# Value weights in halves of 512 columns, and five tiles at once, in the opening of a fused attention and feed-forward kernel

## The diff under test

- The value weights arrive as 16 halves of 512 columns, first the eight left halves (d_wva), then the eight right halves (d_wvb).
- A product of a tile with one half has one PSUM bank. Tiles 0 to 3 have a bank each for the left half and one for the right half, some of them used again; tile 4 is multiplied between them. From tile 5 on it goes tile by tile, as before.
- The drains of tiles 0 to 3 are by half (v_half_out), that of tile 4 and later ones by tile.
- Each of the x tiles 2 to 6 is released by a weight half of its own; tile 0 comes, and is normalised, in two halves.
- A key weight chunk is issued behind GpSimd's work on each of the tiles 5 to 12, instead of right behind the value weights.
- ScalarE runs one small Ln at its start.

```diff
@@ -151,6 +155,12 @@
         return xl15[:] if q == 15 else xlroll[:, q % 4, :]
 
     NP = 10
+    NV = NT + 4
+
+    def vbank(q, eh):
+        if q < 4:
+            return ((2, 3, 4, 5), (6, 7, 2, 3))[eh][q]
+        return 2 + 2 * ((q - 3) % 3) + eh
 
 
 
@@ -162,9 +172,19 @@
 
 
     def sync_program(e):
-        for q in range(NT):
+        e.dma_start(out=x_t[:, 0, 0:512], in_=x_h[0:128, 0:512]).then_inc(d_x[0], 16)
+        e.dma_start(out=x_t[:, 0, 512:1024], in_=x_h[0:128, 512:1024]).then_inc(d_x0b, 16)
+        for q in range(1, NT):
+            if q == 2:
+                e.wait_ge(d_wva[0], 16)
+            if q == 3:
+                e.wait_ge(d_wva[2], 16)
+            if q == 4:
+                e.wait_ge(d_wva[6], 16)
             if q == 5:
-                e.wait_ge(d_wv[6], 16)
+                e.wait_ge(d_wvb[2], 16)
+            if q == 6:
+                e.wait_ge(d_wvb[6], 16)
             e.dma_start(out=x_t[:, q, :], in_=x_h[q * 128:(q + 1) * 128, :]).then_inc(d_x[q], 16)
         for q in range(NP, NT):
             e.wait_ge(a_xl, q + 1)
@@ -204,9 +224,11 @@
         e.iota(rowi[:], pattern=[[0, 1]], channel_multiplier=1,
                allow_small_or_imprecise_dtypes=True).then_inc(g_iota, 1)
         for c in range(NCH):
-            e.dma_start(out=wv_bf[:, c, :], in_=wvT_h[c * 128:(c + 1) * 128, :]).then_inc(d_wv[c], 16)
+            e.dma_start(out=wv_bf[:, c, 0:512],
+                        in_=wvT_h[c * 128:(c + 1) * 128, 0:512]).then_inc(d_wva[c], 16)
         for c in range(NCH):
-            e.dma_start(out=wk_bf[:, c, :], in_=wkT_h[c * 128:(c + 1) * 128, :]).then_inc(d_wk, 16)
+            e.dma_start(out=wv_bf[:, c, 512:1024],
+                        in_=wvT_h[c * 128:(c + 1) * 128, 512:1024]).then_inc(d_wvb[c], 16)
         e.wait_ge(v_eye, 1)
         e.memset(colc[:], 0.0).then_inc(g_mz, 1)
         e.wait_ge(g_mz, 1)
@@ -216,7 +238,10 @@
             e.wait_ge(a_xl, q + 1)
             e.tensor_scalar(out=x_t[:, q, :], in0=x_t[:, q, :], scalar1=t1s[:, q:q + 1],
                             scalar2=nmr[:, q:q + 1], op0=ALU.mult, op1=ALU.add).then_inc(g_t1, 1)
-        e.wait_ge(p_vmm, NT)
+            if 5 <= q < 5 + NCH:
+                c = q - 5
+                e.dma_start(out=wk_bf[:, c, :], in_=wkT_h[c * 128:(c + 1) * 128, :]).then_inc(d_wk, 16)
+        e.wait_ge(p_vmm, NV)
         e.dma_start(out=abA[:].rearrange("p c h k -> p (c h k)"), in_=abp_h[0:128, :]).then_inc(d_ab, 16)
         e.dma_start(out=abB[:].rearrange("p c h k -> p (c h k)"), in_=abp_h[128:256, :]).then_inc(d_ab, 16)
         for q in range(NT):
@@ -311,27 +336,68 @@
 
     def tensor_program(e):
         e.wait_ge(v_eye, 1)
-        for q in range(3):
-            t_norm_transpose(e, q)
+        t_norm_transpose(e, 0)
+        e.wait_ge(v_lnTe, 1)
+        for c in range(2):
+            e.wait_ge(d_wva[c], 16)
+            t_values(e, 0, c, 0)
+        t_norm_transpose(e, 1)
+        e.wait_ge(v_lnTe, 2)
+        for c in range(2):
+            t_values(e, 1, c, 0)
+        for c in range(2, 6):
+            e.wait_ge(d_wva[c], 16)
+            for qt in range(2):
+                t_values(e, qt, c, 0)
+        t_norm_transpose(e, 2)
+        e.wait_ge(v_lnTe, 3)
+        for c in range(6):
+            t_values(e, 2, c, 0)
+        for c in range(6, NCH):
+            e.wait_ge(d_wva[c], 16)
+            for qt in range(3):
+                t_values(e, qt, c, 0)
+        t_norm_transpose(e, 3)
+        e.wait_ge(v_lnTe, 4)
         for c in range(NCH):
-            e.wait_ge(d_wv[c], 16)
-            for qt in range(3):
-                t_values(e, qt, c)
-        t_norm_transpose(e, 3)
-        for q in range(3, NT):
+            t_values(e, 3, c, 0)
+        for c in range(5):
+            e.wait_ge(d_wvb[c], 16)
+            for qt in range(4):
+                if c == 0 and qt >= 2:
+                    e.wait_ge(v_ve, qt - 1)
+                t_values(e, qt, c, 1)
+        t_norm_transpose(e, 4)
+        e.wait_ge(d_wvb[5], 16)
+        for qt in range(4):
+            t_values(e, qt, 5, 1)
+        e.wait_ge(v_lnTe, 5)
+        e.wait_ge(v_ve, 3)
+        for c in range(NCH):
+            t_values(e, 4, c, 0)
+        for c in range(6, NCH):
+            e.wait_ge(d_wvb[c], 16)
+            for qt in range(4):
+                t_values(e, qt, c, 1)
+        e.wait_ge(v_ve, 4)
+        for c in range(NCH):
+            t_values(e, 4, c, 1)
+        t_norm_transpose(e, 5)
+        for q in range(5, NT):
             if q + 1 < NP:
                 t_norm_transpose(e, q + 1)
             if q < NP:
                 e.wait_ge(v_lnTe, q + 1)
             else:
                 e.wait_ge(d_l1[q], 16)
-            e.wait_ge(v_ve, q - 2)
+            e.wait_ge(v_ve, 6 if q == 5 else q + 2)
             for c in range(NCH):
-                t_values(e, q, c)
+                for eh in range(2):
+                    t_values(e, q, c, eh)
         e.wait_ge(d_wk, 16 * NCH)
         for j in range(NCH):
             if j == 1:
-                e.wait_ge(v_ve, NT)
+                e.wait_ge(v_ve, NV)
             if j >= 2:
                 e.wait_ge(a_ke, j - 1)
             t_keys(e, 0, j, 2 * (j % 2))
@@ -372,28 +438,29 @@
                 t_p4(e, Bk, j)
 
 
-    def t_transpose(e, bk, src, done):
+    def t_transpose(e, bk, src, done, q):
         for c in range(NCH):
+            if q == 0 and c == 4:
+                e.wait_ge(a_xl, 1)
             po = bk * 1024 + c * 128
             i = e.transpose(PSb[:, po:po + 128], src[:, c * 128:c * 128 + 128], eye[:])
         i.then_inc(done, 1)
 
     def t_norm_transpose(e, q):
-        e.wait_ge(a_xl, q + 1)
+        if q == 0:
+            e.wait_ge(a_xh, 1)
+        else:
+            e.wait_ge(a_xl, q + 1)
         if q >= 2:
             e.wait_ge(v_lnTe, q - 1)
-        t_transpose(e, q % 2, xlroll[:, q % 4, :], p_lnT)
-
-    def t_values(e, qt, c):
-        po = 1024 + (qt % 3) * 1024
-        if qt < 3 and c == 0:
-            e.wait_ge(v_lnTe, qt + 1)
-        for eh in range(2):
-            i = e.matmul(PS[:, po + eh * 512: po + eh * 512 + 512],
-                         xl_fm[:, c, qt * 128:(qt + 1) * 128],
-                         wv_bf[:, c, eh * 512:(eh + 1) * 512],
-                         start=(c == 0), stop=(c == NCH - 1))
-        if c == NCH - 1:
+        t_transpose(e, q % 2, xlroll[:, q % 4, :], p_lnT, q)
+
+    def t_values(e, qt, c, eh):
+        i = e.matmul(bank(vbank(qt, eh)),
+                     xl_fm[:, c, qt * 128:(qt + 1) * 128],
+                     wv_bf[:, c, eh * 512:(eh + 1) * 512],
+                     start=(c == 0), stop=(c == NCH - 1))
+        if c == NCH - 1 and (qt < 4 or eh == 1):
             i.then_inc(p_vmm, 1)
 
     def t_keys(e, th, j, bk):
@@ -559,14 +626,24 @@
         v_norm_out(e, 1)
         v_norm_out(e, 2)
         v_norm1(e, 3)
+        for q in range(3):
+            v_half_out(e, q, 0)
+        v_norm_out(e, 3)
         v_norm1(e, 4)
-        for q in range(3, NT):
+        v_half_out(e, 3, 0)
+        v_norm1(e, 5)
+        v_norm_out(e, 4)
+        for q in range(4):
+            v_half_out(e, q, 1)
+        v_norm1(e, 6)
+        for q in range(5, NT):
             if q < NP:
                 v_norm_out(e, q)
-            v_values_out(e, q - 3)
+            if q >= 6:
+                v_values_out(e, q - 2)
             if q + 2 < NT:
                 v_norm1(e, q + 2)
-        for q in range(NT - 3, NT):
+        for q in range(NT - 2, NT):
             v_values_out(e, q)
         e.wait_ge(g_mask, 1)
         for q in range(NT + 2):
@@ -675,6 +752,8 @@
 
     def v_stats(e, q, s_bn, s_aggr):
         e.bn_stats(out=bnst[:, q % 2, 0:6], in_=x_t[:, q, 0:512])
+        if q == 0:
+            e.wait_ge(d_x0b, 16)
         e.bn_stats(out=bnst[:, q % 2, 6:12], in_=x_t[:, q, 512:1024]).then_inc(s_bn, 1)
         e.wait_ge(s_bn, q + 1)
         e.bn_aggr(out=mv[:, q, :], in_=bnst[:, q % 2, :]).then_inc(s_aggr, 1)
@@ -685,10 +764,13 @@
         e.tensor_copy(out=xl_fm[:, :, q * 128:q * 128 + 128],
                       in_=PSb[:, po:po + 1024].rearrange("p (c k) -> p c k", k=128)).then_inc(v_lnTe, 1)
 
+    def v_half_out(e, qt, eh):
+        e.wait_ge(p_vmm, 4 * eh + qt + 1)
+        e.tensor_copy(out=vt[:, qt, eh * 512:(eh + 1) * 512], in_=bank(vbank(qt, eh))).then_inc(v_ve, 1)
+
     def v_values_out(e, qt):
-        po = 1024 + (qt % 3) * 1024
-        e.wait_ge(p_vmm, qt + 1)
-        e.tensor_copy(out=vt[:, qt, :], in_=PS[:, po:po + 1024]).then_inc(v_ve, 1)
+        e.wait_ge(p_vmm, qt + 5)
+        e.tensor_copy(out=vt[:, qt, :], in_=bank(vbank(qt, 0), 2)).then_inc(v_ve, 1)
 
     def v_rowmax(e, q):
         e.wait_ge(p_smm, q + 1)
@@ -710,6 +792,7 @@
 
     def scalar_program(e):
         e.wait_ge(g_const, 1)
+        e.activation(out=warm[:], in_=ceps[:], func=AF.Ln, bias=EPS)
         for q in range(NT):
             e.wait_ge(v_aggr, q + 1)
```

(16 more changed lines are left out.)

## What the kernel has to compute

```python
def _L0_attn_ref(x, W):                     # x: 8 x 2048 x 1024, W: 2048 x 1024
    kv = x @ W.T
    K, V = (kv[..., :d], kv[..., d:])
    scores = jnp.einsum('bqd,bkd->bqk', x, K) + mask      # causal
    attn = jax.nn.softmax(scores, axis=-1)
    return x + jnp.einsum('bqk,bkd->bqd', attn, V)

def _L0_ffn_ref(x, rail_maker, rail_up_proj, w_cproj):
    xr = x.reshape(b, t, RAILS, RAIL_W)
    y = jnp.einsum('btri,hrij->bthrj', xr, rail_maker)
    z = jnp.einsum('bthrj,hrkj->bthrk', y, rail_up_proj)
    h = jax.nn.gelu(z.reshape(b, t, -1), approximate=False)
    return h @ w_cproj.T                    # 16384 -> 1024

x = x + _L0_attn_ref(_layernorm(x, axis=-1), L0_attn_W)
x = x + _L0_ffn_ref(_layernorm(x, axis=-1), ...)
```

## The kernel as it stood

| | before |
|---|---|
| time, median of 3 runs | 1108.67 us (1108.19 to 1109.6) |
| span of the profiled execution, slowest core | 1106.7 us |
| spans of the 8 cores | 1103.8 to 1106.7 us |
| TensorE busy | 1066.6 us, 96% |
| VectorE / ScalarE / GpSimd busy | 791.0 / 468.1 / 436.6 us |
| chain that ended last, by line | 70% L475 (the feed-forward products), 4% L392 (the values), 2% DMA of wv_bf, 1% DMA of x_t |

### Its profile

The page is one execution under the profiler, slowest core; times in us unless marked ns, Lnnn a source line. Parts: engine busy times, 40 slices in busy tenths (PEclk is TensorE's granted clock), DMA queues, the critical chain, the costliest instruction groups (busy, mean ns, idle before and its releaser), DMA issues.

```text
span 1106.7 us, 17328 instructions; the slowest of 8 cores (1103.8 to 1106.7 us)
## 1 busy us (share of the span) xinstructions
PE 1066.6 (96%) x5207; PEld 466.2 (42%) x5312; DVE 791.0 (71%) x1216; ACT 468.1 (42%) x604; POOL 436.6 (39%) x459
## 2 busy tenths in 40 slices
PE   4899999998999999999999999999999999999997
PEld 2444444443444444444444444444444444444443
DVE  3760345446887878778887777887878878887786
ACT  4443332224544444444444444444444444444442
POOL 5220011036343443526162626343443526162654
PEclk9999999999999999999999999999999999999999
DMA  9934024385522415050505041322414050405024
GB/s 193 263 58 76 12 41 69 65 113 89 82 37 41 58 20 77 1 78 1 76 1 77 2 75 19 59 39 39 59 19 75 3 77 1 77 1 77 1 114 190
DMA packets 66871, 67.98 MB, mean 61 GB/s; under 512 B 44000, under 2 KB 44000, under 8 KB 66528
## 3 DMA queue, kind: packets, MB, share of 16 engines
q0 software_dynamic: 21024, 39.86, 24.2%
q1 hardware_dynamic: 45760, 27.01, 9.8%
HBM read 88.08 MB, written 8.39 MB: 87 GB/s over the span
## 4 chain that ended last, share of the span: by engine, by line
PE 93%; DMA 2%; DVE 2%; issue 2%; ACT 0%; POOL 0%; DVEq 0%; ACTq 0%; SPq 0%; POOLq 0%
PE PS L475 70%; PE PS L418 5%; PE PS L403 5%; PE PS L443 5%; PE PS L392 4%; PE PS L467 4%; DMA wv_bf<-wvT 2%; DMA x_t<-x 1%; DVE x_t L632 0%; DVE x_t L707 0%; POOL wv_bf L207 0%; PE PS L378 0%; DVE negmax L698 0%; PE PS L433 0%; DVE U L632 0%
## 5 line engine op out<-in xcount | busy, mean ns | idle before, releaser
L632 DVE TENSOR_TENSOR x_t<-PS,x_t 128x512 f32<-128x512 f32 x640 | 439.4, 688 | 165.2 <-PE PS L475 163.2
L815 ACT ACTIVATE h<-PS 128x2048 bf16<-128x2048 f32 x128 | 240.3, 1877 | 192.4 <-PE PS L467 192.4
L475 PE MATMUL PS<-T,h 128*128 128x512 bf16 x1017 | 261.9, 380 | 1.1 <-issue 1.0
L284 POOL TENSOR_TENSOR T<-wlo 128x512 bf16<-128x512 bf16 x64 | 71.8, 1147 | 301.7 <-DVE S L670 301.7
L284 POOL TENSOR_TENSOR T<-whi,T 128x512 bf16<-128x512 bf16 x120 | 139.0, 1190 | 57.5 <-DVE S L670 55.4
L780 ACT COPY x_t<-PS 128x512 f32<-128x512 f32 x128 | 74.6, 583 | 186.8 <-PE PS L475 186.8
L475 PEld LDWEIGHTS PS<-T,h 128*128 128x128 bf16 x1024 | 95.0, 98 | 120.6 <-issue 15.3
L475 PE MATMUL PS<-T,S 128*128 128x512 bf16 x501 | 129.8, 379 | 2.2 <-DVE x_t L632 1.6
L475 PE MATMUL PS<-whi,h 128*128 128x512 bf16 x495 | 130.3, 380 | 1.4 <-DVE U L632 0.6
L475 PE MATMUL PS<-whi,S 128*128 128x512 bf16 x500 | 129.6, 379 | 1.1 <-issue 0.3
L475 PE MATMUL PS<-wlo,S 128*128 128x512 bf16 x501 | 129.8, 379 | 0.6
(11 more groups left out here) (81 smaller groups left out, 924.5 us busy)
## 6 DMA issues: line engine op xcount, KB each, us to landing
wlo<-wcT POOLq DMA_DIRECT2D x64, 256.0 KB, 7.8
whi<-wcT POOLq DMA_DIRECT2D x64, 256.0 KB, 11.9
x_t<-x SPq DMA_DIRECT2D x16, 512.0 KB, 15.6
y<-x_t SPq DMA_DIRECT2D x16, 512.0 KB, 3.5
wv_bf<-wvT POOLq DMA_DIRECT2D x8, 256.0 KB, 16.7
wk_bf<-wkT POOLq DMA_DIRECT2D x8, 256.0 KB, 28.2
abA<-abp POOLq DMA_DIRECT2D x1, 1024.0 KB, 10.2
abB<-abp POOLq DMA_DIRECT2D x1, 1024.0 KB, 16.2
```

Source lines behind the costliest of these rows:

```text
L284: i = e.tensor_tensor(out=out[:, z, :], in0=a[:, z, :], in1=b[:, z, :], op=ALU.subtract)
L475: i = e.matmul(bank(bk), A[:, z, j * 128:(j + 1) * 128], B[:, z, :], start=(first and z == 0), stop=(z == 3), skip_group_check=True)
L632: e.tensor_tensor(out=acc, in0=bank(bk), in1=acc, op=ALU.add).then_inc(v_cpe, 1)
L815: e.activation(out=h[Bk % 2][:, R % 2, :, :, :].rearrange("p z s t -> p z (s t)"), in_=bank(bk, 4).rearrange("p (z k) -> p z k", k=512), f ...
```

## Measured

Slower: a run takes 1.1% more time than it did.

| | before | after |
|---|---|---|
| time, median of 4 runs each | 1108.43 us | 1121.66 us (1120.56 to 1123.11) |
| ratio to before, 95% interval | | 1.0111 [1.0096, 1.0125] |
| span of the profiled execution, slowest core | 1106.7 us | 1119.0 us |
| products of tile 5 begin, over the 8 cores | 40.7 to 43.2 us, median 41.6 | 49.5 to 53.0 us, median 51.2 |
| keys begin (the values have ended), over the 8 cores | 80.0 to 82.5 us, median 81.0 | 92.1 to 95.6 us, median 93.3 |

The kernel became slower by 12.3 us by the ratio (1.11% of 1108.4; the two medians are 13.2 apart). In some executions the cores of one die show a lower granted clock and the time is some per cent longer; these are in no ratio and in no time given here. What an experiment gives back or costs is read from its ratio to before in the same way; as the intervals are 2 to 6 us wide, such a figure holds to about 2 to 3 us.

A forecast was written before the change was run, and what follows sets the result against it. It took x tiles to bound TensorE's opening; transpose of tile 6 at 36.8 us plus 39.1, 2.0 and 1.4 was said to end the values at about 78.3, not 82.65, saving 4.4: 1104.3 us, range 1100.5 to 1107.8.

The forecast's parts named there:

- eighth product: Opening, TensorE: tile 3 times the right value half, forecast at 30 us, after the last value half at about 28.
- the term of 2 us: Opening: from the last value half landing at about 28 us to the product of tile 3's right half at 30.
- the gain that was forecast: End of the values: at about 78.3 us instead of 82.65, 4.4 us saved.
- idle for about 4 us: Before tile 6's transpose: VectorE drains four half banks first, TensorE has only some 2.3 us of work, transpose at 36.8.
- one tile ahead: Opening: five tiles, not four, multiplied before the point from which TensorE works without a real gap.
- quiet queues: Late key weights: the eighth, issued some 60 us in after GpSimd's tile 12, expected to land within 8 us.
- the other side: Eighth key weight: if it took 28.2 us to land, keys would begin at 88 and the kernel take 1114 us.
- the stages behind: After the values: these stages start from the end of the values and should shift with it.
- its last terms: From tile 6's transpose at 36.8: 176 matmuls 39.1 us, four transposes 2.0, low clock 1.4; values end at about 78.3.

## Looking back

### Why the prediction was wrong

The change made the kernel 12.3 us slower, and three of its parts make up what the slowest core lost. They act in the opening, where the order of an engine's own program decides: the four drains of right halves stand ahead of tile 6's statistics on VectorE, x tiles 2 to 4 are held back until value weights have landed, and key weights are in flight beside the DMA transposes. With only the statistics moved ahead of the drains the changed kernel took 1113.9 us (6.5 us back by the ratios), with only the x tiles issued at once 1118.4 (4.0 back), with only the key weights right behind the value weights 1117.8 (3.8 back), and with all three 1109.0, against 1108.7 for the kernel before in the same comparison (ratio 1.0001 [0.9991, 1.0012], 12.2 us back). On a core in the middle of the eight some 10.4 of 12.2 us came back.

- **That TensorE would be done with the first four tiles 2 us after the last value weights: wrong, and the step that failed.** The prediction took the DMA work up to tile 5 for what sets the pace: last value half at about 28 us, eighth product (tile 3, right half) at 30. The last half landed at 28.4 us on the slowest core, as forecast, but the eighth product ended at 42.2, so the term of 2 us measured 13.8. I had counted bytes and products, and not the order in which they could be used. At 28.4 us TensorE had done 24 products, and 48 were left ahead of that end; at 0.22 us each they alone are 10.7 us. One reason is that tile 2 was issued at 9.8 us, when a weight half had landed, and landed at 17.7; VectorE has its statistics ahead of the copy of tile 1's transpose, so TensorE stood idle for 5.3 us with tile 1 and weights at hand. Held back in a similar way in the kernel before, the same three tiles cost 4.1 us; released in the changed kernel they gave 4.0 us back. But this is not all: with the three parts undone TensorE had also done some 24 products when the last half landed (28.5 us), and the fifth tile's products ended at 43.0 us, as in the kernel before (42.9). There the first products go at half pace (0.43 us from one to the next), and waits of about 1 us for each transpose and its copy remain, with a mean granted clock of 0.66 over 5 us behind two of them. So the gain that was forecast was not there to be had with this order of work, even without the three losses.
- **That TensorE would then idle for about 4 us because VectorE drains four half banks ahead of tile 6's statistics, with a low clock behind it: right, but I took it as a small charge on a large gain.** The idle time was 4.41 us. VectorE was idle for 3.75 us until the first drain could start, and the four drains took 2.48 us more, with tile 6 at hand since 32.8 us. The products of tile 5 took 5.1 to 5.8 us, not 3.6, as the granted clock fell to 0.61 on average (most of the stretch at 1.2 GHz, the lower of its two levels, 1.2 and 2.4). With the statistics ahead of the drains the idle time and the low clock were gone, and 6.5 us came back. It is the largest single loss.
- **That the kernel would be one tile ahead (16 products, 3.5 us) when it comes to one tile at a time: wrong.** There was no lead. The products of tile 5 began at 49.5 to 53.0 us instead of 40.7 to 43.2.
- **That late key weights meet quiet queues and land within 8 us: right on the landing, and blind to what they disturb.** The median was 4.3 us; the eighth was issued at 73.6 us on the slowest core, not at some 60, and took 6.1. I gave the other side as key weights that come too late for the keys; they came in time. But one DMA transpose beside them took 7.6 us, not 3.4 at most, and TensorE waited 0.54 to 2.81 us on five of eight cores; behind the longest of these waits the granted clock had a mean of 0.66 over 5 us. Key weights issued late in the kernel before made it 2.8 us slower, with a wait of 5.41 us on its slowest core and the same mean clock behind it. The Trainium skill ("DMA: Bandwidth & Descriptors", Queues, rings and completion order) states that each DMA engine goes round its queues packet by packet; the rise of the median from 3.1 us (the slowest core of the kernel before) to 6.3 us on that core fits this, but no run here separates it from other causes, such as the memory.
- **That the stages behind would shift with the values: right.** From the first key product to the end it is 1023.4 us after and 1024.2 before.
- **The sum:** its last terms (36.8 + 39.1 + 2.0 + 1.4) give 79.3 us and not 78.3, so the saving that it argues for is 3.4 us and not 4.4. Against a miss of 17 us this changes nothing.

A rival was that the halves themselves, in smaller pieces, slow the DMA until weights bind. TensorE in the changed kernel never waited for a value weight, and with the x tiles released it waited 0.6 to 2.3 us over the cores. With the three parts undone the time of the slowest core is that of the kernel before, but the keys begin 2.4 us later by the median, and the median of a run's eight spans is 1.8 us longer. Which of the parts that are left costs this was not tested.

### What to carry to other kernels

Where a weight load and the data it multiplies share the DMA, holding the data back until weights land delays the longer chain (here load, statistics, normalise, transpose, copy), and about 4 us of it came through to the end in both kernels. Before adding drains to an in-order engine, look for what stands behind them: small work that starts the next tile's chain (here 1.6 us of statistics) goes ahead of drains that nothing waits for yet. A load moved out of one busy stretch lands in another; look at which transfers with short deadlines it then runs beside, on every core, since the slowest one sets the time.

### What the runs showed of the hardware

A DMA transpose of one tile took 3.0 to 3.4 us to landing with no key weights in flight, on the slowest core of the kernel before. With casting weight loads in flight one took 7.6 us in the changed kernel, and with the key weights issued late in the kernel before one took 9.6 us on the slowest core, with a median of six of 6.3 us. How long TensorE waited for them varied from core to core between no wait and 5.41 us.

The granted clock fell behind 4.41 us of idle, and in the kernel with the three parts undone also behind two shorter waits (1.27 and 0.94 us on the slowest core, with the eight transposes of one tile between them), on seven of eight cores.

TensorE ran the first stretches of value products at half pace: most of the 10 products behind 5.34 us of idle start 0.38 to 0.43 us apart, the spacing (0.42 to 0.43) of those behind 4.41 us of idle, where the granted clock is 0.50, and the last ones 0.21 to 0.22. But the row of these microseconds gives a granted clock of 1.00:

```profile
20.00:24.00 4.00, 3.83 (x16) 1.00 1.09 226
```

So in the opening the pace of the products has to be read beside that row. Whether the clock was low there, which the pace suggests, no row shows.
